# One power for six columns in the experts' loop of a fused attention and mixture-of-experts kernel

### What is the reference?

```python
x = _ln(src + attn, n1_g, n1_b)
xr = x.reshape(-1, d)
...
def expert(W1, B1, G, Bt, W2, B2, rsc):
    hh = xr @ W1 + B1
    hh = jax.nn.gelu(_ln(hh, G, Bt), approximate=False)      # layer norm over 256 hidden values
    return (hh @ W2 + B2) * rsc + xr
...
sel = jnp.take_along_axis(outs.transpose(1, 0, 2), chosen[:, None, None], axis=1)[:, 0]
moe = sel * jnp.sum(wts, axis=-1, keepdims=True)
return _ln(x + moe.reshape(b, s, d), n2_g, n2_b)             # "the sum": layer norm over 128
...
x = _layernorm(x + _L0_ffn_ref(x, ...), axis=-1)             # "the block": layer norm over 128
```

### What does the change do?

The power for the sum joins the one for the hidden values and the block: one POOL power a turn over six columns (0:2 hidden, 2:4 block, 4:6 sum), in place of one over four and one over two. Both eps additions that POOL made go to DVE, which made the third already. The second half of the sum (times its rstd, plus the block's input, and the block's statistics) is done one turn later than the first half, and so are the block's power, ACT's output rows and POOL's scatters; there is one turn more, and FT has five buffers for four. DVE's centring of the sum stands ahead of the shifts in its turn, not behind them.

```diff
-NFT, NLD = 4, 2
+NFT, NLD = 5, 2
...
+        def stage_columns(i):
+            return slice(0 if i + 1 < NPAIR else 2, 6 if 0 <= i - 1 < NPAIR else 4)
...
-            def hidden_and_block_rstd(i):
-                u = i % 2
-                k = slice(0 if i + 1 < NPAIR else 2, 4 if i >= 2 else 2)
-                if i >= 2:
-                    pool.wait_ge(s_mv4, i - 1)
-                    nc.gpsimd.tensor_scalar(VEX[:, u, 2:4], MVX[:, u, 2:4, SQ], 1.0 / C, EPS, ALU.mult, ALU.add).then_inc(s_vel, 1)
+            def rstds(i):
+                u, k = i % 2, stage_columns(i)
                 if i + 1 < NPAIR:
-                    pool.wait_ge(s_mvx, i + 2)
-                    nc.gpsimd.tensor_scalar(VEX[:, u, 0:2], MVX[:, u, 0:2, SQ], 1.0 / F, EPS, ALU.mult, ALU.add).then_inc(s_vex, 1)
                     pool.wait_ge(s_vex, i + 2)
-                if i >= 2:
-                    pool.wait_ge(s_vel, i - 1)
-                nc.gpsimd.tensor_tensor(RSX[:, u, k], VEX[:, u, k], NH[:, k], ALU.pow).then_inc(s_rsx, 1)
-
-            def sum_rstd(m):
-                pool.wait_ge(s_ve3, m + 1)
-                nc.gpsimd.tensor_tensor(RS3[:, m % 2], VE3[:, m % 2], NH[:, 0:2], ALU.pow).then_inc(s_rs3, 1)
+                if 0 <= i - 3:
+                    pool.wait_ge(s_vel, i - 2)
+                if 0 <= i - 1 < NPAIR:
+                    pool.wait_ge(s_ve6, i)
+                nc.gpsimd.tensor_tensor(RS6[:, i % 2, k], VE6[:, i % 2, k], NH[:, k], ALU.pow).then_inc(s_rs6, 1)
...
-            for i in range(-1, NPAIR + 2):
-                hidden_and_block_rstd(i)
-                if 0 <= i - 1 < NPAIR:
-                    sum_rstd(i - 1)
-                if 0 <= i - 3 < NPAIR:
-                    scatter_rows(i - 3)
+            for i in range(-1, NPAIR + 3):
+                rstds(i)
+                if 0 <= i - 4 < NPAIR:
+                    scatter_rows(i - 4)
             scatter_rows(NPAIR - 1)
...
-            for i in range(NPAIR + 2):
+            for i in range(NPAIR + 3):
                 if i < NPAIR:
                     gelu(i)
                 if i + 3 < NPAIR:
                     copy_x(i + 3)
                 if i + 1 < NPAIR:
                     hidden_normalise(i + 1)
-                if i >= 2:
-                    output_rows(i - 2)
+                if i >= 3:
+                    output_rows(i - 3)
...
-            hidden_statistics(0)
-            shifts(-1)
-            for i in range(NPAIR + 2):
-                if i + 1 < NPAIR:
-                    hidden_statistics(i + 1)
+            for i in range(-1, NPAIR + 3):
+                u, m = i % 2, i + 1
+                if m < NPAIR:
+                    dve.wait_ge(s_h1, m + 1)
+                    two_rows(MV6[:, u, 0:2, :], PS[:, m % 2, :].rearrange("p (k f) -> p k f", k=2)).then_inc(s_mvx, 1)
+                if i >= 3:
+                    dve.wait_ge(s_mv4, i - 2)
+                    nc.vector.tensor_scalar(VE6[:, u, 2:4], MV6[:, u, 2:4, SQ], 1.0 / C, EPS, ALU.mult, ALU.add).then_inc(s_vel, 1)
+                if m < NPAIR:
+                    dve.wait_ge(s_mvx, m + 1)
+                    nc.vector.tensor_scalar(VE6[:, u, 0:2], MV6[:, u, 0:2, SQ], 1.0 / F, EPS, ALU.mult, ALU.add).then_inc(s_vex, 1)
                 if 0 <= i - 1 < NPAIR:
                     weighted_sum(i - 1)
+                    two_rows(MV6[:, u, 4:6, :], FT[:, (i - 1) % NFT]).then_inc(s_mv3, 1)
+                    dve.wait_ge(s_mv3, i)
+                    stt(VE6[:, u, 4:6], MV6[:, u, 4:6, SQ], 1.0 / C, XS[:, i - 1, :, CEPS], ALU.mult, ALU.add).then_inc(s_ve6, 1)
+                if 0 <= i - 2 < NPAIR:
+                    block_sum(i - 2)
+                    two_rows(MV6[:, 1 - u, 2:4, :], FT[:, (i - 2) % NFT]).then_inc(s_mv4, 1)
+                if 0 <= i - 1 < NPAIR:
+                    sum_centred(i - 1)
                 shifts(i)
-                if 0 <= i - 1 < NPAIR:
-                    block_sum(i - 1)
```

More of the change, by code:

```diff
@@ L150, in build @@
         ONE3 = sb("ONE3", [P, P], bf16)
-        MVX = sb("MVX", [P, 2, 4, 3])
-        VEX, RSX, NBX = (sb(n, [P, 2, 4]) for n in ("VEX", "RSX", "NBX"))
-        MV3, VE3, RS3 = sb("MV3", [P, 2, 2, 3]), sb("VE3", [P, 2, 2]), sb("RS3", [P, 2, 2])
+        MV6 = sb("MV6", [P, 2, 6, 3])
+        VE6, RS6 = (sb(n, [P, 2, 6]) for n in ("VE6", "RS6"))
+        NBX = sb("NBX", [P, 2, 4])
         NB = sb("NB", [P, NT])
@@ L316, in build @@
         s_h1 = sem("hidden_done")
-        s_mvx = sem("hidden_mean_variance")
+        s_mvx, s_mv3, s_mv4 = (sem(f"{n}_statistics") for n in ("hidden", "sum", "block"))
         s_vex, s_vel = sem("hidden_variance_plus_eps"), sem("block_variance_plus_eps")
-        s_rsx = sem("hidden_and_block_rstd")
+        s_ve6 = sem("variances_plus_eps")
+        s_rs6 = sem("rstds")
         s_nbx = sem("hidden_and_block_shift")
@@ L325, in build @@
         s_f1 = sem("weighted_sum_ready")
-        s_mv3 = sem("sum_mean_variance")
-        s_ve3 = sem("sum_variance_plus_eps")
-        s_rs3 = sem("sum_rstd")
         s_f2 = sem("block_sum_steps")
-        s_mv4 = sem("block_mean_variance")
         s_f4 = sem("output_rows_ready")
@@ L515, in _ @@
             pool.wait_ge(s_stk0, 4)
+            for a in (MV6, VE6):
+                nc.gpsimd.memset(a[:], 1.0).then_inc(s_stk0, 1)
             pool.wait_ge(s_zf, 64)
@@ L1187, in hidden_normalise @@
                     o = nc.scalar.activation(HN[:, u, k, :], PS[:, u, k * F:(k + 1) * F], ACT.Identity,
-                                             scale=RSX[:, i % 2, k:k + 1], bias=NBX[:, i % 2, k:k + 1])
+                                             scale=RS6[:, i % 2, k:k + 1], bias=NBX[:, i % 2, k:k + 1])
                 o.then_inc(s_nrm, 1)
@@ L1202, in output_rows @@
             def output_rows(m):
-                i = m + 2
+                i = m + 3
                 act.wait_ge(s_nbx, i + 2)
@@ L1206, in output_rows @@
                     f = FT[:, m % NFT, k, :]
-                    o = nc.scalar.activation(f, f, ACT.Identity, scale=RSX[:, i % 2, 2 + k:3 + k], bias=NBX[:, i % 2, 2 + k:3 + k])
+                    o = nc.scalar.activation(f, f, ACT.Identity, scale=RS6[:, i % 2, 2 + k:3 + k], bias=NBX[:, i % 2, 2 + k:3 + k])
                 o.then_inc(s_f4, 1)
@@ L1524, in _ @@
             nc.vector.tensor_copy(TEXPI[:], TEXP[:]).then_inc(s_te, 1)
[L1526 to L1530, removed]
             def weighted_sum(m):
@@ L1540, in weighted_sum, with block_sum @@
                 dve.wait_ge(s_f1, m + 1)
[L1541 to L1553, removed]
+            def sum_centred(m):
                 for k in range(2):
                     f = FT[:, m % NFT, k, :]
-                    o = stt(f, f, MV3[:, m % 2, k, MEA:MEA + 1], ROWS[:, 2, :], ALU.subtract, ALU.mult)
+                    o = stt(f, f, MV6[:, (m + 1) % 2, 4 + k, MEA:MEA + 1], ROWS[:, 2, :], ALU.subtract, ALU.mult)
                 o.then_inc(s_f2, 1)
-                dve.wait_ge(s_rs3, m + 1)
+            def block_sum(m):
                 dve.wait_ge(s_f2, 2 * m + 1)
@@ L1561, in block_sum, with shifts @@
                     f = FT[:, m % NFT, k, :]
-                    o = stt(f, f, RS3[:, m % 2, k:k + 1], XS[:, m, k, C:2 * C], ALU.mult, ALU.add)
+                    o = stt(f, f, RS6[:, (m + 1) % 2, 4 + k:5 + k], XS[:, m, k, C:2 * C], ALU.mult, ALU.add)
                 o.then_inc(s_f2, 1)
                 dve.wait_ge(s_f2, 2 * m + 2)
-                two_rows(MVX[:, u, 2:4, :], FT[:, m % NFT]).then_inc(s_mv4, 1)
-            hidden_statistics(0)
-            shifts(-1)
-            for i in range(NPAIR + 2):
-                if i + 1 < NPAIR:
-                    hidden_statistics(i + 1)
+            def shifts(i):
+                u, k = i % 2, slice(stage_columns(i).start, 4)
+                dve.wait_ge(s_rs6, i + 2)
+                stt(NBX[:, u, k], MV6[:, u, k, MEA], -1.0, RS6[:, u, k], ALU.mult, ALU.mult).then_inc(s_nbx, 1)
+            for i in range(-1, NPAIR + 3):
[9 more added lines that the diff above has]
+                    nc.vector.tensor_scalar(VE6[:, u, 0:2], MV6[:, u, 0:2, SQ], 1.0 / F, EPS, ALU.mult, ALU.add).then_inc(s_vex, 1)
                 if 0 <= i - 1 < NPAIR:
                     weighted_sum(i - 1)
+                    two_rows(MV6[:, u, 4:6, :], FT[:, (i - 1) % NFT]).then_inc(s_mv3, 1)
[6 more added lines that the diff above has]
+                    sum_centred(i - 1)
                 shifts(i)
-                if 0 <= i - 1 < NPAIR:
-                    block_sum(i - 1)
 def host_consts():
```

### What did one profiled run look like?

One profiled execution on the slowest core, in us unless ns is written; L12 is line 12 of the kernel. 1 busy time (PEld: TensorE's weight loads), 2 busy tenths in 40 slices (PEclk: granted clock), 3 DMA queues, 4 the chain that ended last, 5 costly groups with the idle time before them and its releaser, 6 DMA issues.

```text
span 457.1 us, 9339 instructions
## 1 busy us (share of the span) xinstructions
PE 400.4 (88%) x3339; PEld 280.0 (61%) x3339; DVE 259.3 (57%) x550; ACT 202.7 (44%) x413; POOL 124.9 (27%) x182
## 2 busy tenths in 40 slices
PE   6999999999999998779899999999988299687640
PEld 6799999999999997444344444444554144576430
DVE  0554435354434446477899999995585600387760
ACT  2333343433243332682087777787511100587740
POOL 7820000000000001463111111110331273368885
PEclk9899999999999999989999999999999789998965
DMA  5931100111010620069513333230000023600000
GB/s 161 331 36 31 29 29 2 29 29 29 29 29 0 194 83 1 3 184 334 211 37 75 76 75 73 73 73 24 1 2 0 23 105 113 190 20 27 29 30 5
DMA packets 36201, 32.34 MB, mean 71 GB/s; under 512 B 8449, under 2 KB 31585, under 8 KB 35660
## 3 DMA queue, kind: packets, MB, share of 16 engines
q1 hardware_dynamic: 34700, 28.77, 22.6%
q0 software_dynamic: 1472, 3.18, 1.9%
HBM read 18.49 MB, written 13.84 MB: 71 GB/s over the span
## 4 chain that ended last, share of the span: by engine, by line
PE 66%; POOL 12%; DVE 8%; issue 5%; DMA 4%; ACT 3%; POOLq 0%; SPq 0%; DVEq 0%; ACTq 0%
PE PS L838 8%; PE PS L689 5%; PE PS L909 5%; PE PS L708 5%; PE PS L713 5%; PE PS L675 5%; PE PS L726 5%; POOL out L617 4%; PE PS L732 4%; PE PS L822 4%; POOL sorted_rows L594 3%; PE PS L850 3%; DMA ARENA<-sorted_rows 3%; PE PS L845 2%; DVE NM L1366 2%
## 5 line engine op out<-in xcount | busy, mean ns | idle before, releaser
L1042 ACT ACTIVATE ARENA<-PS 128x512 f32<-128x512 f32 (+1 forms) x96 | 58.0, 605 | 121.9 <-PE PS L689 42.5
L1153 ACT ACTIVATE PT<-PS 128x512 f32<-128x512 f32 x128 | 69.8, 601 | 39.0 <-PE PS L909 38.7
L1366 DVE TENSOR_REDUCE NM<-PS 128x4 f32<-128x1024 f32 x66 | 78.1, 1211 | 4.9 <-PE PS L822 4.3
L850 PE MATMUL PS<-XT,IDN 128*128 128x512 f32 (+1 forms) x116 | 54.4, 609 | 7.4 <-issue 7.4
L523 POOL TENSOR_SCALAR VE<-MV 128x4 f32<-128x4 f32 x4 | 0.8, 196 | 155.5 <-DVE MV L1305 155.4
L838 PE MATMUL PS<-PT,VS 128*32 128x256 f32 x512 | 40.9, 391 | 0.0
L850 PEld LDWEIGHTS PS<-XT,IDN 128*128 128x128 f32 x116 | 21.8, 199 | 30.6 <-issue 30.1
L1268 DVE TENSOR_TENSOR ARENA<-PS,IDN 128x512 f32<-128x512 f32 x24 | 16.6, 692 | 38.2 <-PE PS L713 38.2
L909 PE MATMUL PS<-STK 51*128 51x256 bf16 x256 | 35.7, 272 | 1.3 <-ACT PT L1153 0.5
L1277 DVE COPY ARENA<-PS 128x512 f32<-128x512 f32 x22 | 15.2, 692 | 26.8 <-PE PS L732 26.8
L1263 DVE TENSOR_TENSOR ARENA<-PS,MASK 128x512 f32<-128x512 f32 x24 | 15.5, 686 | 23.8 <-PE PS L700 23.8
(11 more groups left out here) (206 smaller groups left out, 735.9 us busy)
## 6 DMA issues: line engine op xcount, KB each, us to landing
ARENA<-in_lw SPq DMA_DIRECT2D x12, 321.0 KB
STK<-key_rows SPq DMA_DIRECT2D x18, 192.0 KB, 3.4
STK<-query_rows SPq DMA_DIRECT2D x18, 192.0 KB, 3.6
sorted_rows<-VS SPq DMA_DIRECT2D x2, 1430.0 KB, 7.3
ARENA<-sorted_rows SPq DMA_DIRECT2D x11, 260.0 KB, 3.0
key_rows<-ARENA SPq DMA_DIRECT2D x6, 384.0 KB, 5.9
query_rows<-ARENA SPq DMA_DIRECT2D x6, 384.0 KB, 5.6
W<-in_w SPq DMA_DIRECT2D x2, 1024.0 KB, 6.3
```

The costliest lines, as they stand in the source:

```text
L850: mm(PS[:, 4, 0:width], IDN[:], XTF[:, 0:width], start=True, stop=True)
L1042: copy = lambda out, in_: nc.scalar.activation(out, in_, ACT.Copy)
L1153: nc.scalar.activation(PT[:, (2 * j + k) % 4], PS[:, 4 + k, :].rearrange("p (h t) -> p h t", h=2), ACT.Exp).then_inc(s_exp, 1)
L1366: nc.vector.tensor_reduce(NM[:, slot, j // 4, :, h:h + 2, j % 2], PS[:, 2 * (j % 2):2 * (j % 2) + 2, :].rearrange("p g (h t) -> p g h t", ...
```

### What were the times without the change?

| what | value |
|---|---|
| median of three runs | 459.2 us |
| the profiled execution | 459.05 us, span 457.1 us |
| mean granted TensorE clock | 0.957 |
| PE busy | 400.4 us (88%) |
| DVE busy | 259.3 us (57%) |
| ACT busy | 202.7 us (44%) |
| POOL busy | 124.9 us (27%) |
| share of the chain that ended last | PE 66%, POOL 12%, DVE 8%, issue 5%, DMA 4%, ACT 3% |

### Did it help?

Run time stayed within half a per cent, down by 0.4%.

| kernel | median | lowest to highest | runs | ratio to the kernel before (95% interval) |
|---|---|---|---|---|
| before | 458.42 us | 458.03 to 459.37 | 7 | 1 |
| changed | 457.41 us | 455.58 to 458.0 | 7 | 0.996 (0.9942 to 0.9978) |

The change makes the kernel about 0.4% faster: 1.0 us by the medians, 1.8 us by the ratio. The two differ because the changed kernel's seven runs lie in two groups, three at 455.6 to 455.7 and four at 457.4 to 458.0. Their mean granted clock differs as well: 0.966 in each of the three, 0.957 to 0.961 in the four. The profiled execution is of the upper group: 457.59 us, span 455.8 us, clock 0.959.

What follows compares the result with a forecast made beforehand. POOL's turn was taken to bound the experts' loop, falling from 4.87 to 3.97 us. Gain 5.4, drain 2.5, first turns 0.1: about -2.7, with 0.5 kept back; 459.2 - 2.2 = 457.0 us, 8 in 10 between 455.5 and 459.4.

Steps and rivals of the forecast that it cites:

- POOL bounds the turn: Experts' loop, once rows are scattered: POOL's work fills each pair's turn, 4.87 us from one power to the next.
- Six columns take 1.39 us, so a turn takes 3.97: POOL's turn: additions (0.56) and second power (0.69) go, two more columns add 0.35, so 4.87 us becomes 3.97.
- A loop over two turns closes at 3.9 a turn, just under POOL's limit: Wide power waits for the weighted sum: 4.89, 1.25, 1.39 and perhaps 0.3 for handing over, 7.8 us over two turns.
- DVE's work stays near 3.65 us a turn: Experts' loop: DVE's work per turn, an estimate, stays near 3.65 us.
- The additional turn costs 2.5 us in the drain: Loop's end: two scatters with a narrow power add about 3.3 us, some 0.8 was there before, 2.5 net.
- The first turns lose only 0.1 us: Turns without scatters slow to 3.9 us from 3.6, but the first scatter starts a turn later: some 0.1 lost.
- 5.4 less 2.5 less 0.1: Whole loop: six turns gain 0.90 us each, 5.4; the drain costs 2.5, the first turns 0.1; net about -2.7.
- 0.5 us held back for the clock, which was harmless before: Matmuls at a lower granted clock now stand in the loop over two turns; 0.5 us of gain kept back.

### Why was the prediction right, and where a size was off?

The forecast was 457.0 us, 2.2 us under a base of 459.2; measured were 457.41 us against 458.42, 1.0 us less by the medians, ratio 0.996 (0.9942 to 0.9978). That the time came within 0.4 us is in part luck: the base was 0.8 us too high, and the gain by the medians 1.2 us smaller than the forecast's. The mechanism was right, with the sizes below.

**The main cause: POOL's turn set the pace of the experts' loop, and the change took about 0.8 us off each of six turns, and gave most of it back at both ends.** In the traces the six full turns (from POOL's power in turn 4 to that in turn 10) fell from 28.93 to 24.25 us (-4.68), the drain behind them, up to the last scatter, grew from 13.28 to 15.55 (+2.27), and the stretch ahead of them, from the loop's first power, from 19.11 to 20.15 (+1.04). The net is -1.37 us in the loop.

- *POOL bounds the turn.* Right. Taking the two additions off POOL and nothing else brought the kernel before from 458.7 to 454.7 us (ratio 0.9915) and its turn from 4.82 to 4.27 us; putting them back in the changed kernel brought it to 461.55 us, with a turn of 4.50. The time follows what POOL has to do. In the changed kernel it no longer bounds the turn alone, as the next three points show.
- *Six columns take 1.39 us, so a turn takes 3.97.* Nearly right: 1.32 to 1.36 for the power, 1.53 at most, and 4.04 for the turn. POOL's own turn, without waits, was 3.92. Turns came to 0.78 us saved each and not 0.90, since the turn before was 4.82 on average and POOL waited 0.81 us in all, in three of the six turns, for DVE's addition.
- *A loop over two turns closes at 3.9 a turn, just under POOL's limit* (the merged power waits for a pair's weighted sum, which waits for matmuls that need an earlier power). The loop is there, but it is no shorter than POOL's turn. Where no scatters held POOL, powers came 3.66 and 4.27 us apart in turn, 7.93 for two, against 3.92 a turn for POOL, and each of POOL's waits was ended by DVE's addition for the sum. The forecast put 0.3 us for handing over and 4.89 from normalise to the end of the output; in the turn read, these were about 0.5 and 5.05.
- *DVE's work stays near 3.65 us a turn.* It was 3.8: DVE was busy for 15.11 of the 16 us from 415 to 431, at 4.04 us a turn; in the kernel before it was busy for 10.54 of them.
- *The additional turn costs 2.5 us in the drain.* Nearly right: 2.27. The turn itself took 3.27 us, as forecast (3.3), and the two turns ahead of it became 1.00 us shorter (4.23 and 4.23 to 3.91 and 3.55), not 0.8.
- *The first turns lose only 0.1 us.* This is the term that was mis-sized most: they lost 1.04. Two things that it left out stand behind it. The first two powers were made over four columns, though only two hold anything then, and took 1.04 and 1.01 us in place of 0.72 and 0.70; and the granted clock fell to half its level, 1.2 of 2.4 GHz, for part of 392 to 400 (0.78 and 0.79 on the mean), behind an idle time of PE of 2.07 us. With the first powers narrow and no fall there, the stretch took 19.22 us, 0.11 over the kernel before; with the clock held up but the powers wide it took 19.75. So the fall cost some 0.4, and the width the rest: 0.32 and 0.31 us in the two powers. Each size rests on one trace, and in the one with narrow powers a load of the sorted rows landed late, so that the first power began 0.84 us later. Apart from that, the forecast's own terms (5.4 less 2.5 less 0.1) come to 2.8 and not to its 2.7, and the turn without scatters that it took for the kernel before, 3.6 us, was 3.87 in the trace (401.81 to 405.68).
- *0.5 us held back for the clock, which was harmless before.* Right in kind. With matmuls that nobody reads put in three of PE's gaps the kernel before did not change (ratio 0.9995, 0.9986 to 1.0005), although its clock rose over the last two pairs from 0.88 and 0.69 to 1.00. In the changed kernel with its first two powers narrowed, a fall over the last two pairs set the next power back by 1.5 us, 5.40 in place of 3.91. Where it fell differed from trace to trace, so the whole cost of the clock on the median was not measured: the changed kernel took 456.21 us with its gaps so filled, against 457.41, which is no difference that the intervals bear out (0.9933 to 0.9966, and 0.9942 to 0.9978).

What the prediction did not ask is which half of the change earns. The merged power saves 0.23 us a turn over two powers (4.27 to 4.04; the second power's 0.69 goes, some 0.3 comes back in the width of the first, and the loop over two turns and DVE's work allow little more), and pays with a turn more in the drain and with a power that must wait for the sum. Against the kernel with the additions on DVE alone it gains 1.35 us in six turns and loses 1.20 ahead of them and 2.46 in the drain: 2.3 us net, and 457.41 against 454.72 us. The additions are the cheap half: they keep the order of everything else, and DVE had room. With them on DVE alone, DVE was busy for 13.98 of the 16 us from 415 to 431 and still waited three times there for POOL's power (0.54, 0.34 and 0.34 us); in the changed kernel one such wait, of 0.24 us, is left in the same stretch. What the fifth row buffer and the earlier centring of the sum do by themselves was not tried.

The scatter of 128 rows takes POOL 0.97 to 1.12 us, twice a turn; with the gaps the two are the largest part of its turn. The Trainium skill, page Perfetto Trace Analysis, section DMA Instruction — SWDGE (GPSIMD), says that such a window ends when the descriptors are written, not when the data has moved. The traces agree: in the changed kernel's, the 22 scatters held POOL for 1.04 us at most, and their rows landed 2.1 us after the issue at the earliest.

```profile
L611 POOL DMA_INDIRECT out<-STK,ARENA x22: 966/978/1039, 413.1 to 451.4; - x22
DMA to landing us min/median/max: 2.1/2.2/3.2
```

### What carries over to other kernels?

When an engine is full turn after turn, sum its operations one by one, and take away first what leaves the order of the rest as it is: two additions of 0.19 us, with their gaps 0.56, were worth 3.9 us over the loop, where merging two powers, which also moved a dependence and added a turn, cost 2.3. Price a deeper pipeline by its fill and drain as well as by its turn: here eleven pairs were too few to earn back one more turn. Sum the engine that takes the work over too: in the changed kernel it was busy for 15.11 of 16 us, so a further cut at POOL alone can earn little there (an estimate from these busy times; no run tried it). Time both halves of such a change alone.

### What did the runs show of the hardware?

- POOL's power (exponent by tensor, 128 partitions, fp32) took mostly 0.69 to 0.76 us for two columns (up to 0.86 for the sum's own), 1.01 to 1.06 for four and 1.32 to 1.36 for six: some 0.16 a column above a base of 0.4. One of the nine wide ones took 1.53 in the changed kernel's trace.
- An addition over 128x2 took mostly 0.19 to 0.21 us on POOL, and 0.15 to 0.17 on DVE; in the changed kernel it took 0.36 to 0.38 there in the five turns where it ended within 0.05 us of the end of POOL's first scatter (413.77 to 414.13 us, the scatter's end at 414.13). The Trainium skill, page GPSIMD Engine Reference, section Key points, has DVE about twice as fast at elementwise work; at two columns the traces show less, a factor of about 1.2, and the gain came from which engine was full.
- An idle time of PE of about 2 us was followed by a fall of the granted clock in some places and not in others. In the kernel before, an idle time of 1.82 us at the loop's start was not (1.00 from 388 to 400), one of the same length over the last pairs was (0.88 and 0.69 from 432 to 440). In the changed kernel one of 2.07 us at the start was (0.78 and 0.79), one of 1.82 us that ended at 433.04 was not (1.00 from 432 to 436). With three idle times filled, the changed kernel's clock stayed at 1.00 from 388 to 440 in the one trace taken; the kernel before still had 0.77 and 0.80 from 416 to 424.
- An fp32 matmul of 512 columns takes 0.9 us at full clock (3.60 us for four) and shows in the trace as two.
